# A vision tower on one core: value rows sent through HBM, constants and expert weights reordered, the last tiles placed without a fetch

## The chip, the cores and the metric

The kernel runs on one core of a Trainium2 chip. The metric is the device time of one execution in microseconds, the median of several runs. A core has five engines that work beside each other, each through its own list of instructions in order: TensorE (PE, with its weight loads PEld), VectorE (DVE), ScalarE (ACT), GpSimd (POOL) and SyncE (SP). Engines wait for each other by semaphores that are written by hand here. Transfers are issued by SP, ACT and POOL, and run on 16 DMA engines.

## The reference

64 images of 3 x 96 x 96 become 36 tokens of 256 numbers each. Then comes one attention layer (16 heads of 16 channels) with a layernorm, and one block with grouped attention (8 key and value heads, rotary positions, causal mask), a second root-mean-square norm, and a mixture of 8 experts of which each token takes 2, with a layernorm at the end. All is float32.

```python
h = tok(x)                                     # patches @ W + b + pos
h = layernorm(h + attn(h))                     # 16 heads, softmax over 36 tokens of one image
# in the block:
h1 = rmsnorm(x, ln1_w)                         # q, k, v, rope, causal softmax
x = x + ao @ wo
h2 = rmsnorm(x, ln2_w)
probs = softmax(h2 @ router_w); topv, topi = top_k(probs, 2); weights = topv / sum(topv)
act = silu(h2 @ w_gate[e]) * (h2 @ w_up[e]) * weights[e]
out = layernorm(x + sum over e of act @ w_down[e])
```

## The kernel before, in words

**Attention stage.** Three images make a group of 108 rows, 22 groups in all, the last with one image. The work is a pipeline written out by hand: in step s of 27, group s is in layer 0 (lag 0), group s-1 finishes layer 0 (lag 1), group s-2 starts layer 1 (lag 2), and so on to lag 5. Every engine has a `body(s, par, step)` that lists its share of a step in a fixed order, with `live(step, lag)` to leave out what has no group. Steps 0 to 5 are written out, steps 6 to 19 are a loop of two steps a turn, and steps 20 to 26 (the drain, from `LOOP_END`) are written out again.

For the product of weights with values, each layer l needs the value rows of an image on other partitions and three times over. ACT copies the values from PSUM to `vs[l]` (L526 for layer 0, L544 for layer 1), SP spreads them with 9 transfers of 36 x 256 into `vrep[l]` (`spread_v`, L300; both sides are in SBUF), and POOL multiplies them with a mask into `vx[l]` (`expand_v`, L352). `expand_v(0, s+1)` stands late in step s, `expand_v(1, s-2)` early in the next step, ahead of `low_x(0)` (L359). TensorE's `project_v` waits for that `low_x`, the low part of the transposed input: products that need float32 are made of three products of high and low parts, and POOL makes the low parts. In step 1 POOL also makes the low parts of five weights (L409), whose high parts ACT makes at the end of that step (L562).

**Start.** SP issues the first patches, the tokenizer's weights, the second patches, then half of the constants; ACT issues the other half. All engines wait for `consts_loaded` ahead of step 0 and for `late_loaded` ahead of step 1.

**Expert weights.** The weights of expert 0 and 1 (2688 KB each) are loaded into `raw[0]` and `raw[1]` during the drain, in eight pieces of 672 KB that POOL issues in steps 20 to 24 (L421). POOL's scatters of token rows to the experts' regions (L387) and the zero rows (L426) are in the same queue. ACT splits expert 0 as soon as it has come and the attention is over.

**Expert stage.** 43 tiles of 128 rows, each of one expert, run through TensorE. ACT copies each result to `yb` (L1152), SP stores it (L1035), POOL fetches it again (`fetch`, L1099) and places it by an indirect transfer in `yk` (`place`, L1112). `place(j)` first does `fetch(j + 2)`. Only tile 42 is placed straight from `yb`.

**End.** When all tiles are placed, POOL loads the rows in 18 transfers (L1132), TensorE adds them in PSUM to the residual (L1363; the residual's part is added first), VectorE takes the statistics of nine batches and refines the inverse root (`statistics`, `refine`), ACT writes the normalized rows and SP stores them.

```python
def place(j, i, at):
    if at is None or at + 2 < TILES:
        fetch(j + 2, (i + 2) % 4, None if at is None else at + 2)
    pool.wait_ge(idx_ready, alone(pool, j + 1))
```

Of the kernel before, what the change touches and what calls it, by code (L numbers as in the profile page):

```python
# [57 lines left out]
PIECES = 4  # L58
PIECE = EXPERT_COLS // PIECES
WEIGHT_PIECES = {}  # L60
for i, at in enumerate((0, 1, 2, 2, 3, 3, 4, 4)):
    WEIGHT_PIECES.setdefault(LOOP_END + at, []).append((i // PIECES, i % PIECES))
assert PIECE * PIECES == EXPERT_COLS


def program(nc, patches, tok_w, tok_b, pos, a_wqk, a_wv, a_wo, b_wqk, b_wv, b_wo, ln1, ln2, router,
# [9 lines left out]
    yk = nc.dram_tensor("token_rows_out", [2 * TOKENS, DIM], f32, kind="Internal").ap()  # L76
    residual = nc.dram_tensor("residual", [GROUPS * ROWS, DIM], f32, kind="Internal").ap()

    ctx = ExitStack()
    with ctx:  # L80
# [30 lines left out]
        names = ("x_t", "xt", "qk", "v", "qm", "kx", "vs", "vrep", "vx", "s", "mx", "z", "e", "ri",  # L111
# [35 lines left out]
        y_in = [sem(f"y_in{i}") for i in range(3)]  # L147
# [72 lines left out]
        def early(*free):  # L220
            n = 1
            for f in free:
# [35 lines left out]
        late_consts = [(wo[0], a_wo), (win[0:ROWS], window), (wqk[1], b_wqk), (wv[1], b_wv), (ln1c[:], ln1),  # L258
                       (cosT, rope_cos), (sinT, rope_sin), (hm4b, headmask4b), (rotm, rotate), (wo[1], b_wo), (cau[0:ROWS], causal),
                       (ln2w[0:ROWS], ln2), (routw, router), (rb[:], region_base),  # L260
# [4 lines left out]
        def steps(eng, body):  # L265

            for s in range(PEEL):
                if s == 1:
                    eng.wait_ge(late_loaded, 16 * len(late_consts))
# [10 lines left out]

        def live(step, lag):

            return step is None or lag <= step < GROUPS + lag
# [4 lines left out]
        def attention_sp(sp):  # L288
            sp.dma_start(pat[0], patches[:, 0:1].rearrange("p o (t r) -> p (o t) r", r=ROWS)).then_inc(pat_loaded[0], 16)
            sp.dma_start(tokw, tok_w).then_inc(tokw_loaded, 16)  # L290
            sp.dma_start(pat[1], patches[:, 1:2].rearrange("p o (t r) -> p (o t) r", r=ROWS)).then_inc(pat_loaded[1], 16)
            for dst, src in consts[0::2]:
                sp.dma_start(dst, src).then_inc(consts_loaded, 16)
            for dst, src in late_consts[0::2]:
                sp.dma_start(dst, src).then_inc(late_loaded, 16)

            def spread_v(l):
                for h in range(3):
                    for b in range(IPG):
                        sp.dma_start(vrep[l][SEQ * h:SEQ * (h + 1), b],  # L300
                                     vs[l][SEQ * b:SEQ * (b + 1)]).then_inc(AB[l]["vrep"], 16)

            def body(s, par, step):
# [8 lines left out]
                if live(step, 0):  # L312
# [3 lines left out]
                    spread_v(0)  # L316
                if live(step, 2):
# [4 lines left out]
                    spread_v(1)  # L322
# [8 lines left out]
        def attention_pool(pool):  # L331
# [14 lines left out]
            def expand_v(l, n):  # L346

                pool.wait_ge(AB[l]["vrep"], 144 * n)
                if past(n - 1):
# [5 lines left out]
                                ALU.mult).then_inc(AB[l]["vx"], 1)  # L355

# [8 lines left out]
            def body(s, par, step):  # L365
# [48 lines left out]
                if step == LOOP_END:  # L414
                    pool.wait_ge(AB[0]["v"], 3)
                    pool.wait_ge(AB[1]["v"], 1)
                    pool.wait_ge(AB[0]["y"], 2)
                    pool.wait_ge(pat_low, len(to_split))
# [11 lines left out]
        def attention_act(act):  # L430
            for dst, src in consts[1::2]:
                act.dma_start(dst, src).then_inc(consts_loaded, 16)
            for dst, src in late_consts[1::2]:
# [62 lines left out]
            def body(s, par, step):  # L496
# [25 lines left out]
                if live(step, 0):  # L522
                    if past(s):
                        act.wait_ge(AB[0]["vrep"], 144 * s)
# [15 lines left out]
                if live(step, 2):  # L540
                    if past(s - 2):
                        act.wait_ge(AB[1]["vrep"], 144 * s - 288)
# [14 lines left out]
                if live(step, 1):  # L557
                    copy_ot(0, Lb[0], s)
                if step == 1:
                    act.wait_ge(ln_folded, 2 * KT)  # L560
                    for w, w_parts in to_split:
                        A.activation(w_parts[0][:], w, ACT.Copy).then_inc(pat_high, 1)  # L562
# [20 lines left out]
        def attention_dve(dve):  # L583
# [64 lines left out]
            def body(s, par, step):  # L648
                rows = last_rows(step, 4)
                nR = s - 3  # L650
                if step == 1:
                    for t in range(KT):
                        V.tensor_scalar(wqk[1][:, t], wqk[1][:, t], ln1c[:, t:t + 1], None, ALU.mult).then_inc(ln_folded, 1)
                        V.tensor_scalar(wv[1][:, t], wv[1][:, t], ln1c[:, t:t + 1], None, ALU.mult).then_inc(ln_folded, 1)
# [12 lines left out]
                if live(step, 0):  # L667
                    dve.wait_ge(embedded, s + 1)
                    V.tensor_tensor(xa[par][0:ROWS], Lb[3][0:ROWS, 0:DIM], posb[0:ROWS], ALU.add).then_inc(x_ready, 1)
                if live(step, 2):  # L670
# [307 lines left out]
        rows_in = y_in + y_placed + y_fetched[0:2]  # L978
# [479 lines left out]
```

## Time and profile before

| | us |
|---|---|
| runs: median (lowest to highest) | 911.93 (909.96 to 912.16) |
| the profiled execution: its own time | 912.74 |
| its span in the profile | 911.0 |
| TensorE busy | 830.6 (91%) |
| POOL busy | 533.5 (59%) |
| VectorE busy | 523.2 (57%) |
| ScalarE busy | 349.9 (38%) |

The span runs from the first to the last instruction; the 1.7 us around it belong to the execution too. Of the span, the attention loop takes from about 100 to 415 us, the drain to 499, the experts from 510 to 876, and the final sums the rest. The chain of work that ended last is TensorE for 79%; SP's issues are 5% of it, waits of no shown cause 5%, transfers 4%. Busy shares are means over these stages, so each is read by itself. In a row of the timeline the brackets at the end tell how long the engine was idle ahead of the instruction, and what ended that; a tile that is named `work` is one of many that lie in one large buffer.

### The profile page before, as it was taken

The page shows a single profiled execution, that of the slowest core. Times are in us where ns is not written, and L with a number is a line of the kernel's source. Part 1 is how long each engine was busy: PE and PEld are TensorE (multiplying, and loading weights), DVE is VectorE, ACT ScalarE, POOL GpSimd, SP SyncE. Part 2 cuts the span into 40 slices and gives each one's busy share as a digit, 9 for nine tenths or more (in the row PEclk, how much of TensorE's full clock was granted, in tenths as well). Part 3 has the DMA queues.
Part 4 walks back from the last instruction along what each step waited for, and adds up shares of the span by engine and source line. Part 5 has one row for each costly group of instructions (what it writes and reads, how often), then busy time and mean ns, then how long its engine had stood idle before and what let it go on. Part 6 is the DMA issues. An engine that isn't in the chain of part 4 may idle for free.

```text
span 911.0 us, 20636 instructions
## 1 busy us (share of the span) xinstructions
PE 830.6 (91%) x6131; PEld 753.8 (83%) x6132; DVE 523.2 (57%) x1435; ACT 349.9 (38%) x942; POOL 533.5 (59%) x510
## 2 busy tenths in 40 slices
PE   5779999999999999999763599999999999999986
PEld 4668998999989999998653499999999999999952
DVE  1456667777677776775654554545545554545527
ACT  1434565656656566654444211111121111112115
POOL 2354565666665766655565698644647377784151
PEclk8889999999999999999895699999999999999998
DMA  6111222222222222212253634314140134443137
GB/s 206 44 46 52 57 76 66 67 66 78 66 72 65 67 78 61 76 51 84 71 175 103 200 145 156 145 39 150 35 153 26 35 126 156 138 152 93 58 92 248
DMA packets 61654, 88.23 MB, mean 97 GB/s; under 512 B 19477, under 2 KB 49482, under 8 KB 60852
## 3 DMA queue, kind: packets, MB, share of 16 engines
q1 hardware_dynamic: 47904, 41.26, 16.1%
q0 software_dynamic: 11216, 45.02, 14.6%
q10 hardware_dynamic: 2500, 1.52, 0.6%
q8 instruction: 17, 0.28, 0.1%
q14 instruction: 17, 0.14, 0.1%
HBM read 51.27 MB, written 22.80 MB: 81 GB/s over the span
## 4 chain that ended last, share of the span: by engine, by line
PE 79%; SPq 5%; issue 5%; DMA 4%; DVE 3%; POOL 3%; ACT 1%; ACTq 0%; POOLq 0%; DVEq 0%
PE L L788 7%; PE X L1294 5%; PE Y L813 4%; PE X L1295 4%; PE X L1296 4%; SPq L300 4%; PE L L1296 4%; PE L L1295 4%; PE L L1294 4%; PE X L813 4%; PE L L1318 4%; PE L L765 4%; PE Y L1295 3%; PE Y L1294 3%; PE Y L1296 3%
## 5 line engine op out<-in xcount | busy, mean ns | idle before, releaser
L1224 DVE CAST act_high<-L 128x512 fp32r<-128x512 f32 x86 | 53.7, 624 | 167.0 <-PE L L1318 167.0
L1069 POOL TENSOR_TENSOR w_high<-raw,nil 128x5376 fp32r<-128x5376 f32 x7 | 64.0, 9148 | 76.3 <-PE L L1296 76.3
L363 POOL TENSOR_TENSOR ot_low<-work,ot_high 128x216 fp32r<-128x216 f32 x44 | 24.9, 566 | 126.5 <-ACT ot_high L493 126.5
L1294 PE MATMUL L<-w_high,act_high 128*128 x301 | 92.0, 306 | 0.0
L352 POOL TENSOR_TENSOR work<-work 108x768 f32<-108x768 f32 x44 | 69.2, 1574 | 37.5 <-DMA work<-work 36.3
L1296 PE MATMUL L<-w_high,act_low 128*128 x301 | 85.4, 284 | 0.0
L788 PE MATMUL L<-work 128*128 128x108 f32 x616 | 81.1, 285 | 4.4 <-ACT xt_high L463 3.0
L1295 PE MATMUL L<-w_low,act_high 128*128 x301 | 85.0, 283 | 0.0
L1071 POOL TENSOR_TENSOR w_low<-raw,w_high 128x5376 fp32r<-128x5376 f32 x7 | 82.8, 11824 | 0.5
L788 PEld LDWEIGHTS L<-work 128*128 128x128 f32 x616 | 75.5, 199 | 8.6 <-ACT xt_high L463 6.2
L1145 ACT ACTIVATE sg<-Y 128x384 f32<-128x384 f32 x43 | 21.1, 491 | 148.4 <-PE Y L1296 148.4
L1294 PE MATMUL X<-w_high,xhigh 128*128 x172 | 68.8, 400 | 1.3 <-DVE xlow L1226 1.2
L1295 PE MATMUL X<-w_low,xhigh 128*128 x172 | 68.3, 397 | 0.0
L1296 PE MATMUL X<-w_high,xlow 128*128 x172 | 67.9, 395 | 0.0
L1145 ACT ACTIVATE sg<-X 128x512 f32<-128x512 f32 x43 | 25.8, 599 | 96.6 <-PE X L1296 96.6
L1294 PE MATMUL Y<-w_high,xhigh 128*128 x172 | 61.5, 358 | 0.0
L1295 PE MATMUL Y<-w_low,xhigh 128*128 x172 | 58.2, 338 | 0.0
L1296 PE MATMUL Y<-w_high,xlow 128*128 x172 | 58.0, 337 | 0.0
L1294 PEld LDWEIGHTS L<-w_high,act_high 128*128 128x128 f32 x301 | 57.6, 191 | 0.1
L1295 PEld LDWEIGHTS L<-w_low,act_high 128*128 128x128 f32 x301 | 57.6, 191 | 0.0
L1296 PEld LDWEIGHTS L<-w_high,act_low 128*128 128x128 f32 x301 | 57.3, 190 | 0.0
L1112 POOL DMA_INDIRECT token_rows_out<-yt,cidx x42 | 43.1, 1026 | 22.2 <-issue 10.9
(229 smaller groups left out, 2396.4 us busy)
## 6 DMA issues: line engine op xcount, KB each, us to landing
raw<-in_expert_w POOLq DMA_DIRECT2D x6, 2688.0 KB, 9.1
work<-work SPq DMA_DIRECT2D x396, 36.0 KB
work<-in_patches SPq DMA_DIRECT2D x22, 324.0 KB, 3.1
xa<-expert_rows_in SPq DMA_DIRECT2D x43, 128.0 KB, 2.1
raw<-in_expert_w POOLq DMA_DIRECT2D x8, 672.0 KB, 5.9
yt<-expert_rows_out POOLq DMA_DIRECT2D x42, 128.0 KB, 2.4
raw<-token_rows_out POOLq DMA_DIRECT2D x18, 256.0 KB, 4.6
expert_rows_out<-rr SPq DMA_DIRECT2D x22, 128.0 KB, 1.7
```

The source lines that it names most:

```text
L300: sp.dma_start(vrep[l][SEQ * h:SEQ * (h + 1), b], vs[l][SEQ * b:SEQ * (b + 1)]).then_inc(AB[l]["vrep"], 16)
L352: P.tensor_tensor(vx[l][0:ROWS].rearrange("p b (h d) -> p b h d", d=VW)[:, :, :, 0:HD], vrep[l][0:ROWS].rearrange("p b (h d) -> p b h d", ...
L788: last = T.matmul(qk_bank[:, j * ROWS:(j + 1) * ROWS], wqk[l][:, t, j * 128:(j + 1) * 128], xt[l][:, t, 0:ROWS], start=t == 0, stop=t == K ...
L813: last = T.matmul(ps[0:ROWS, r, t * 144:(t + 1) * 144], qm[l][64 * r:64 * r + 64, t, b], keys[64 * r:64 * r + 64, :, SEQ * b:SEQ * (b + 1) ...
L1069: P.tensor_tensor(h, raw[e % RAW][:], nil[:].to_broadcast([128, EXPERT_COLS]), ALU.add).then_inc(high_part, 1)
L1071: P.tensor_tensor(l, raw[e % RAW][:], h, ALU.subtract).then_inc(experts_ready, 1)
L1112: P.indirect_dma_start(yk, bass.IndirectOffsetOnAxis(cidx[i][:, 0:1], 0), src, None, bounds_check=2 * TOKENS - 1, oob_is_err=False)\
L1145: A.activation(sgb[h][:], S[h][:, 0, 0:HALF[h]], ACT.Silu).then_inc(sg[h], 1)
L1224: V.tensor_copy(high, src).then_inc(high_done, 1)
L1294: T.matmul(ps, x[0], w_high, start=start, stop=False)
L1295: T.matmul(ps, x[0], w_low, start=False, stop=False)
L1296: return T.matmul(ps, x[1], w_high, start=False, stop=stop)
```

## The change

It has seven parts:

1. `spread_v` stores the value rows of a group to a buffer in HBM (`value_rows`), SP waits for that, and three loads of 36 x 3 x 256 take the place of the nine transfers. ACT may overwrite `vs` as soon as the store is done. In the last group only one image is moved.
2. The tokenizer's weights are issued first on ACT; on SP all constants come first, then SP waits for them, and only then come the second patches and eight late weights. The 15 other late constants are all on ACT.
3. The high and low parts of the tokenizer's weights and of layer 0's value weights are made in step 0 in place of step 1.
4. VectorE folds `ln1` into layer 1's weights behind `xa` in step 1, not ahead of it.
5. The two first experts' weights are loaded whole, both in step 24, behind the last `expand_v(1)` and ahead of the subtraction of the maximum.
6. Tiles 41 and 42 are placed from `yb`; tile 41 is not fetched again.
7. `refine` has 5 operations for a batch and `statistics` none of its own: the variance and the epsilon are added in the first of the five.

```diff
         def attention_sp(sp):
             sp.dma_start(pat[0], patches[:, 0:1].rearrange("p o (t r) -> p (o t) r", r=ROWS)).then_inc(pat_loaded[0], 16)
-            sp.dma_start(tokw, tok_w).then_inc(tokw_loaded, 16)
-            sp.dma_start(pat[1], patches[:, 1:2].rearrange("p o (t r) -> p (o t) r", r=ROWS)).then_inc(pat_loaded[1], 16)
             for dst, src in consts[0::2]:
                 sp.dma_start(dst, src).then_inc(consts_loaded, 16)
-            for dst, src in late_consts[0::2]:
+            sp.wait_ge(consts_loaded, 16 * len(consts))
+            sp.dma_start(pat[1], patches[:, 1:2].rearrange("p o (t r) -> p (o t) r", r=ROWS)).then_inc(pat_loaded[1], 16)
+            for dst, src in late_weights:
                 sp.dma_start(dst, src).then_inc(late_loaded, 16)

-            def spread_v(l):
+            def spread_v(l, n, images):
+                sp.dma_start(value_rows[l][0:images * SEQ], vs[l][0:images * SEQ]).then_inc(AB[l]["v_out"], 16)
+                sp.wait_ge(AB[l]["v_out"], 16 * n)
                 for h in range(3):
-                    for b in range(IPG):
-                        sp.dma_start(vrep[l][SEQ * h:SEQ * (h + 1), b],
-                                     vs[l][SEQ * b:SEQ * (b + 1)]).then_inc(AB[l]["vrep"], 16)
+                    sp.dma_start(vrep[l][SEQ * h:SEQ * (h + 1), 0:images],
+                                 value_rows[l][0:images * SEQ].rearrange("(b k) d -> k b d", k=SEQ)).then_inc(AB[l]["vrep"], 16)
...
                 if live(step, 3):
                     expand_v(1, s - 2)
+                if step == GROUPS + 2:
+                    pool.wait_ge(AB[0]["v"], 3)
+                    pool.wait_ge(AB[1]["v"], 1)
+                    pool.wait_ge(AB[0]["y"], 2)
+                    pool.wait_ge(pat_low, len(to_split))
+                    for e in range(RAW):
+                        pool.dma_start(raw[e][:], expert_w[:, e]).then_inc(expert_loaded[e], 16)
                 if live(step, 0):
                     low_x(0, s + 1)
+                if step == 0:
+                    pool.wait_ge(tokw_loaded, 16)
+                    low_weights(0, 2)
...
                 if step == 1:
-                    pool.wait_ge(tokw_loaded, 16)
-                    for i, (w, w_parts) in enumerate(to_split):
-                        pool.wait_ge(pat_high, i + 1)
-                        P.tensor_tensor(w_parts[1][:], w, w_parts[0][:], ALU.subtract).then_inc(pat_low, 1)
+                    low_weights(2, len(to_split))
...
-                for e, piece in WEIGHT_PIECES.get(step, ()):
-                    col = slice(piece * PIECE, (piece + 1) * PIECE)
-                    pool.dma_start(raw[e][:, col], expert_w[:, e, col]).then_inc(expert_loaded[e], 16)
...
         def attention_act(act):
+            act.dma_start(tokw, tok_w).then_inc(tokw_loaded, 16)
             for dst, src in consts[1::2]:
                 act.dma_start(dst, src).then_inc(consts_loaded, 16)
-            for dst, src in late_consts[1::2]:
+            for dst, src in late_consts:
                 act.dma_start(dst, src).then_inc(late_loaded, 16)
...
-                    if at == TILES - 1:
+                    if at is not None and at >= TILES - 2:
                         pool.wait_ge(dw_loaded[par], 8 * j + 16 - 8 * par)
                         P.tensor_copy(cidx[i][:], dw[:, row_of(j, at), 0]).then_inc(idx_ready, 1)
                         return
...
-                    if at == TILES - 1:
-                        pool.wait_ge(y_copied, TILES)
+                    if at is not None and at >= TILES - 2:
+                        pool.wait_ge(y_copied, at + 1)
                         src = yb[at % 2][:]
...
-                    V.tensor_scalar(ve[:, b], mvs[:, b, :, 1:2], LN_EPS, None, ALU.add).then_inc(refined, 1)
...
-                    V.tensor_tensor(t, y, y, ALU.mult).then_inc(refined, 1)
+                    V.scalar_tensor_tensor(u, mvs[:, b, :, 1:2], LN_EPS, y, ALU.add, ALU.mult).then_inc(refined, 1)
                     dve.wait_ge(refined, n + 1)
-                    V.tensor_tensor(t, t, v, ALU.mult).then_inc(refined, 1)
+                    V.tensor_tensor(t, u, y, ALU.mult).then_inc(refined, 1)
```

How the order of instructions changes, at three places. SP in the attention loop, one step, before and in the change (`work<-work` is a spread from `vs` to `vrep`):

```order
L307 REGISTER_ALU
L310 ISA
L310 DMA work<-in_patches 128x648
L300 DMA work<-work 36x256 x18
L325 ISA
L325 DMA residual<-res 108x256
```

```order
L310 DMA work<-in_patches 128x648
L313 REGISTER_ALU
L297 DMA value_rows<-work 108x256
L298 REGISTER_ALU
L300 DMA work<-value_rows 36x3x256 x3
L155 REGISTER_ALU x2
L297 DMA value_rows<-work 108x256
L298 REGISTER_ALU
L300 DMA work<-value_rows 36x3x256 x3
```

Eighteen transfers became two stores and six loads; each store has a wait behind it.

POOL in step 24 of the drain, before and in the change (`raw<-in_expert_w` are the expert weights, `expert_rows_in<-h` the scatters):

```order
L352 TENSOR_TENSOR work<-work 108x48x16
L378 TENSOR_TENSOR work<-work,mx 108x576
L387 DMA expert_rows_in<-h_0_1,slot 20352x258
L387 DMA expert_rows_in<-h_1_1,slot 20352x258
L396 TENSOR_TENSOR res<-rr,hc 108x256
L421 DMA raw<-in_expert_w 128x1344 x2
L426 DMA expert_rows_in<-zero 128x258
```

```order
L352 TENSOR_TENSOR work<-work 108x48x16
L386 DMA raw<-in_expert_w 128x5376 x2
L394 TENSOR_TENSOR work<-work,mx 108x576
L403 DMA expert_rows_in<-h_0_1,slot 20352x258
L403 DMA expert_rows_in<-h_1_1,slot 20352x258
L412 TENSOR_TENSOR res<-rr,hc 108x256
L431 DMA expert_rows_in<-zero 128x258
```

The last two pieces stood behind the scatters of this step; the two whole loads stand ahead of them, and the pieces of steps 20 to 23 are gone.

POOL in steps 0 and 1, before and in the change (`a_` in the waits is layer 0; L409 and L361 make low parts of weights):

```order
L359 TENSOR_TENSOR xt_low<-work,xt_high 128x216 [waits a_xt]
L352 TENSOR_TENSOR work<-work 108x48x16 [waits a_vrep]
L359 TENSOR_TENSOR xt_low<-work,xt_high 128x216 [waits a_xt,late_loaded]
L363 TENSOR_TENSOR ot_low<-work,ot_high 128x216 [waits a_ot]
L352 TENSOR_TENSOR work<-work 108x48x16 [waits a_o,a_vrep]
L409 TENSOR_TENSOR tokw_low<-raw,tokw_high 128x1536 [waits pat_high,tokw_loaded]
L409 TENSOR_TENSOR wv_low<-raw,wv_high 128x512 [waits pat_high]
```

```order
L365 TENSOR_TENSOR xt_low<-work,xt_high 128x216 [waits a_xt]
L361 TENSOR_TENSOR tokw_low<-raw,tokw_high 128x1536 [waits pat_high,tokw_loaded]
L361 TENSOR_TENSOR wv_low<-raw,wv_high 128x512 [waits pat_high]
L352 TENSOR_TENSOR work<-work 108x48x16 [waits a_vrep]
L365 TENSOR_TENSOR xt_low<-work,xt_high 128x216 [waits a_xt,late_loaded]
L369 TENSOR_TENSOR ot_low<-work,ot_high 128x216 [waits a_ot]
L352 TENSOR_TENSOR work<-work 108x48x16 [waits a_o,a_vrep]
```

Two of the five low parts moved from behind step 1's expansion to ahead of step 0's.

## Rows read from the trace of the kernel before

**Rows 1.** Windows: stretch, length, busy time by engine, PEclk granted clock, DMA share, GB/s

```profile
52.00:56.00 4.00, 4.00 (x21) 3.79 (x20) 1.06 (x1) 2.08 (x6) 0.57 (x1) 0.57 0.08 21
150.00:200.00 50.00, 48.81 (x448) 45.76 (x447) 34.43 (x110) 31.19 (x94) 31.39 (x37) 1.00 0.24 67
421.00:425.00 4.00, 3.75 (x20) 3.75 (x21) 0.71 (x4) 1.98 (x7) 3.50 (x5) 0.57 0.09 26
445.00:451.00 6.00, 5.31 (x25) 5.31 (x26) 0.59 (x2) 1.88 (x6) 4.13 (x5) 0.51 0.13 37
```

**Rows 2.** Timeline of SP and POOL, a loop step: start, length, instruction, idle before

```profile
132.69 13.92 SPq L300 DMA_DIRECT2D work<-work  x18
...
148.50 1.50 POOL L352 TENSOR_TENSOR work<-work 108x768 f32<-108x768 f32 x1 [0.98 <-DMA work<-work]
```

**Rows 3.** Timeline of POOL, PE and DVE, drain

```profile
419.18 1.49 POOL L352 TENSOR_TENSOR work<-work 108x768 f32<-108x768 f32 x1 [3.35 <-DMA work<-work]
...
421.25 0.55 PE L765 MATMUL L<-wv_high,xt_high 128*108 128x256 f32 x1 [1.82 <-POOL xt_low L359]
...
442.32 1.49 POOL L352 TENSOR_TENSOR work<-work 108x768 f32<-108x768 f32 x1 [3.63 <-DMA work<-work]
...
445.69 0.55 PE L765 MATMUL L<-wv_high,xt_high 128*108 128x256 f32 x1 [3.21 <-POOL xt_low L359]
...
477.50 1.49 POOL L352 TENSOR_TENSOR work<-work 108x768 f32<-108x768 f32 x1 [3.75 <-DMA work<-work]
...
495.07 0.47 DVE L708 SCALAR_TENSOR_TENSOR h<-rr,nrm,work 36x256 f32<-36x256 f32 x1
```

**Rows 4.** Source lines L325, L1035, L1059, L1099: issue ns, landing us (min/median/max)

```profile
L325 SPq DMA_DIRECT2D residual<-res x22: 304/372/792, 107.9 to 494.7; - x22
...
DMA to landing us min/median/max: 1.7/1.7/6.9
...
DMA to landing us min/median/max: 8.9/9.1/10.6
...
DMA to landing us min/median/max: 2.2/2.4/10.6
```

**Rows 5.** Timeline of DVE and PE, start

```profile
6.92 5.14 PE L773 MATMUL L<-raw,work 128*108 128x256 f32 x12 [6.92 <-DMA raw<-in_tok_w]
...
12.93 0.42 DVE L589 TENSOR_TENSOR work<-work 108x256 f32<-108x256 f32 x1 [11.77 <-DMA base_row<-in_base_rows]
...
13.80 0.42 DVE L669 TENSOR_TENSOR xa<-L,work 108x256 f32<-108x256 f32 x1
...
15.51 3.75 PE L788 MATMUL L<-work 128*128 128x108 f32 x16 [0.76 <-ACT xt_high L463]
```

**Rows 6.** Timeline of POOL, DVE and PE, steps 0 to 2; source line L409

```profile
29.75 1.50 POOL L352 TENSOR_TENSOR work<-work 108x768 f32<-108x768 f32 x1 [13.65 <-DMA work<-work]
...
46.31 4.52 DVE L628 TENSOR_SCALAR pair_m<-pair_s,mv 108x2 f32<-108x2 f32 x1
...
49.27 1.55 POOL L412 TENSOR_TENSOR pat_low<-work,pat_high 128x648 fp32r<-128x648 f32 x1
...
51.53 0.40 PE L779 MATMUL L<-ident,hb 108*128 108x108 f32 x2 [2.59 <-ACT hb L511]
...
L409 POOL TENSOR_TENSOR wv_low<-raw,wv_high x2: 1267/1269/1271, 44.4 to 46.8; 128x512 fp32r<-128x512 f32 x2
...
L409 POOL TENSOR_TENSOR tokw_low<-raw,tokw_high x1: 3445/3445/3445, 41.0 to 41.0; 128x1536 fp32r<-128x1536 f32 x1
```

**Rows 7.** Timeline of POOL and PE, end

```profile
874.15 0.55 POOL L1099 DMA_DIRECT2D yt<-expert_rows_out  x1 [5.94 <-DMA expert_rows_out<-hc]
...
876.01 0.33 SPq L1035 DMA_DIRECT2D expert_rows_out<-rr  x1
...
879.08 0.97 POOL L1112 DMA_INDIRECT token_rows_out<-rr,cidx  x1 [0.30 <-issue]
...
885.58 5.30 PE L1363 MATMUL X<-raw,ident 128*128 128x512 f32 x8 [2.35 <-DMA raw<-token_rows_out]
```

More of the change, by code:

```diff
@@ L76, in program @@
     yk = nc.dram_tensor("token_rows_out", [2 * TOKENS, DIM], f32, kind="Internal").ap()
+    value_rows = [nc.dram_tensor(f"value_rows{l}", [ROWS, DIM], f32, kind="Internal").ap() for l in range(2)]
     residual = nc.dram_tensor("residual", [GROUPS * ROWS, DIM], f32, kind="Internal").ap()
@@ L146, in program @@
         dw_loaded = [sem(f"dw_loaded{i}") for i in range(2)]
-        y_in = [sem(f"y_in{i}") for i in range(3)]
+        y_in = [sem("y_in")]
         spare_zeroed, base_loaded, rows_ready = (sem(n) for n in ("spare_zeroed", "base_loaded", "rows_ready"))
@@ L257, in program @@
                   (eio[:], expert_iota), (base_row[:], base_rows)]
[L258 to L260 removed]
+        late_weights = [(wo[0], a_wo), (wqk[1], b_wqk), (wv[1], b_wv), (cosT, rope_cos), (sinT, rope_sin), (rotm, rotate),
+                        (wo[1], b_wo), (ln2w[0:ROWS], ln2)]
+        late_consts = [(win[0:ROWS], window), (ln1c[:], ln1), (hm4b, headmask4b), (cau[0:ROWS], causal),
+                       (routw, router), (rb[:], region_base),
                        (thr[:], thresholds), (tid[:], tile_ids), (bef[:], before), (cstep[:], col_step),
@@ L279, in split_count, with images @@
             return g - EMBED_FIRST + 1 + len(to_split)
+        def images(step, lag):
+            return LAST_ROWS // SEQ if step == GROUPS - 1 + lag else IPG
         def live(step, lag):
@@ L315, in body @@
                         sp.wait_ge(AB[0]["vx"], s)
-                    spread_v(0)
+                    spread_v(0, s + 1, images(step, 0))
                 if live(step, 2):
@@ L321, in body @@
                         sp.wait_ge(AB[1]["vx"], before_it)
-                    spread_v(1)
+                    spread_v(1, now, images(step, 2))
                 if live(step, 4):
@@ L355, in expand_v, with low_weights @@
                                 ALU.mult).then_inc(AB[l]["vx"], 1)
+            def low_weights(first, end):
+                for i in range(first, end):
+                    w, w_parts = to_split[i]
+                    pool.wait_ge(pat_high, i + 1)
+                    P.tensor_tensor(w_parts[1][:], w, w_parts[0][:], ALU.subtract).then_inc(pat_low, 1)
             def low_x(l, n):
@@ L558, in body @@
                     copy_ot(0, Lb[0], s)
+                if step == 0:
+                    act.wait_ge(tokw_loaded, 16)
                 if step == 1:
                     act.wait_ge(ln_folded, 2 * KT)
-                    for w, w_parts in to_split:
-                        A.activation(w_parts[0][:], w, ACT.Copy).then_inc(pat_high, 1)
+                for w, w_parts in {0: to_split[:2], 1: to_split[2:]}.get(step, ()):
+                    A.activation(w_parts[0][:], w, ACT.Copy).then_inc(pat_high, 1)
                 if step is None or EMBED_FIRST <= step + 2 < GROUPS:
@@ L650, in body @@
                 nR = s - 3
[L651 to L654, printed above, removed]
                 if live(step, 2):
@@ L669, in body @@
                     V.tensor_tensor(xa[par][0:ROWS], Lb[3][0:ROWS, 0:DIM], posb[0:ROWS], ALU.add).then_inc(x_ready, 1)
+                if step == 1:
+                    for t in range(KT):
+                        V.tensor_scalar(wqk[1][:, t], wqk[1][:, t], ln1c[:, t:t + 1], None, ALU.mult).then_inc(ln_folded, 1)
+                        V.tensor_scalar(wv[1][:, t], wv[1][:, t], ln1c[:, t:t + 1], None, ALU.mult).then_inc(ln_folded, 1)
                 if live(step, 2):
@@ L977, in program @@
         assert BATCHES * 2 == OUT_TILES
-        rows_in = y_in + y_placed + y_fetched[0:2]
-        rows_in_first = [0] * 3 + [16 * ((TILES - 1 - i) // 4 + 1) for i in range(4)] + [16 * ((TILES - 1 - i) // 4 + (i < (TILES - 1) % 4)) for i in range(2)]
+        rows_in = y_in + y_placed + y_fetched
+        rows_in_first = [0] + [16 * ((TILES - 1 - i) // 4 + 1) for i in range(4)] + [16 * ((TILES - 3 - i) // 4 + 1) for i in range(4)]
         yrow = raw[1][:, 0:YRING * 4 * DIM].rearrange("p (i k g d) -> p i k g d", i=YRING, k=2, d=DIM)
@@ L982, in program @@
         stats, mvs = sb("stats", [128, BATCHES, 2, 6]), sb("mvs", [128, BATCHES, 2, 2])
-        lnv, root, ve, tq, uq, inv, off = (sb(n, [128, BATCHES, 2, 1]) for n in ("lnv", "root", "ve", "tq", "uq", "inv", "off"))
+        lnv, root, tq, uq, inv, off = (sb(n, [128, BATCHES, 2, 1]) for n in ("lnv", "root", "tq", "uq", "inv", "off"))
         cidx = [sb(f"cidx{i}", [128, 1], u32) for i in range(4)]
```

36 lines of the change are left out of this document (13 added, 23 removed).

## The prediction

> **What bounds the kernel now.** I read the windows first, then the order of time on each engine at the four places that the change touches, then the landing times of the transfers. In the attention loop the windows show TensorE busy 48.81 of 50 us at the full clock [rows 1]: nothing that only shortens a wait of another engine gains there. The spread of the value rows is long but hidden. SP issues 18 transfers in a row, 13.92 us, and POOL's second expansion then waits 0.98 us for the last of them, while TensorE does not wait [rows 2]. The same chain is not hidden in the drain (steps 20 to 24), when the expert weights share the DMA engines: POOL waits 3.35, 3.63 and 3.75 us for value rows, and TensorE waits behind it 1.82 and 3.21 us for the low part of x [rows 3]. After such waits TensorE's granted clock is 0.57 and 0.51, the 1.2 GHz level, for the next 4 and 6 us [rows 1]. The start and the end have waits of their own [rows 5, 6, 7]. The experts' stage between them is not touched.
>
> **Part by part.** Sums are against the profiled execution, 912.74 us, which lies 0.81 above the median of the three runs.
>
> *The spread, in the loop: 0.* Nine issues go, 0.77 us each from one start to the next (13.92/18). In their place come one store, a wait for it, and three loads. The store is priced by the expert rows' store, 1.7 us to land [rows 4], plus a third of a microsecond of issue. An issue of 36 partitions by three rows is not in the trace: 0.77 us if the cost goes by partitions, 2.3 if it goes by rows of 1 KB. I take 0.77, because the residual's 108 rows are issued in 0.372 us [rows 4], so rows are not what it goes by. A last load lands in about 2.4 us, as a row fetch does [rows 4]. One spread is then 0.4 + 1.7 + 2.3 = 4.4 us on SP, two are 8.8, and the second lands at 132.7 + 8.8 + 2.4 = 143.9, if its own copy is there in time, against 148.50 [rows 2]. POOL's 0.98 us goes. TensorE gets nothing of it, as it is busy. What is queued behind the new wait on SP are the second spread, the residual store and the next patches; 4.4 us are freed for them.
>
> The Trainium skill (DMA: Bandwidth & Descriptors, section "Anatomy of one DMA") speaks against a trip through HBM: each transfer has a fixed cost of about 2 us, most of it the receipt, heaviest for HBM. By it store and load cost an estimated 2.25 us each beside issue, 0.4 us more a spread than by my rows, and the sum would still be 892, for the loop has 3 us left.
>
> *The start: 1.7 us.* The first product runs from 6.92 us and takes 5.14, so it ends at 12.06. The constants' wait ends at 12.93, and xa follows at 13.80 behind four small setup operations [rows 5]. Now the second patch block and 1.65 MB of weights come behind the constants, so that, by the sizes in the lists, about 2.3 MB are ahead of or beside the last constant in place of some 3.5. Constants then land about a third earlier, near 9 to 10 (an estimate), and xa starts when the product ends, 12.1: 1.7 us. Fifteen small constants move to ACT's issue list and keep it busy some 3 us longer; ACT is first needed near 13, for the transposes of xa. Ends: 0 if these small transfers hold the constants back, and 4.3 if TensorE, idle for half a microsecond and no longer 2.3, comes to the full clock before step 0's projections, which took 3.75 us [rows 5].
>
> *Splitting weights in steps 0 and 1: 4.2 us.* In step 1 POOL runs five low parts back to back (3.45 and four of 1.27 us), then the patches' low part, to 50.82 us. A VectorE operation of two columns that starts at 46.31 takes 4.52 us, and ends when POOL's run does. TensorE waits for it 2.59 us [rows 6] and is then busy for 4.00 us at a granted clock of 0.57 [rows 1]: at 1.00 that is 2.3, so up to 1.7, of which I count 1.6. With the two largest low parts in step 0, POOL's run is 4.7 us shorter and over before 46.3. Cover: in step 0 POOL has a wait of 13.65 us for value rows [rows 6], where 4.7 us fit. What is late next: the folds of ln1, moved behind xa, and the two masks behind them, may meet POOL's run; up to 1 us. Ends 2.6 (the clock falls anyway, or the masks come late) and 4.5.
>
> *Expert weights behind the last expansion: 10.1 us.* No weights cross the value rows in steps 20 to 23, and the spread is shorter, so rows are there before POOL asks. In step 21 TensorE's 1.82 us go and 1.6 of the slow stretch behind it (3.75 us of work at 0.57). In step 22 it is 3.21 and 2.3 (5.31 at 0.51, less what waits for ACT anyway) [rows 1, 3]. Of step 23's and 24's waits, 3.75 for the longest [rows 3], I take 1.6, under half, since scores and maxima come at about the same time. The price: two loads of 2688 KB are issued together near 476 on the old clock. One alone lands in 9.1 us [rows 4], so both by some 494, and ScalarE wants the first only near 498. Behind them in POOL's queue are the scatters of that step, for which VectorE's last normalization, at 495.07 [rows 3], waits: 0.4 us lost. 3.4 + 5.5 + 1.6 - 0.4 = 10.1; ends 6 (waits go, the clock stays low) and 11.5.
>
> *The last two tiles and the final normalization: 3.9 us.* POOL's fetch of tile 41 waits 5.94 us for its store, and holds up the placing of 39 to 42. The last placing starts at 879.08, though its rows were copied at 876.01. Now it starts at 876.3: 2.8 us. TensorE is then not idle for 2.35 us before the sums, and need not take 5.30 us for its first eight [rows 7]; but transfers and products of the later batches nearly fill this stage, so I add only 1.1 for that and for the operation less that VectorE does in each of nine batches. Ends 2.5 and 4.6.
>
> Sum: 1.7 + 4.2 + 10.1 + 3.9 = 19.9; 912.74 - 19.9 = 892.8, and 892.0 on the level of the median.
>
> **Rivals.** *The spread gets slower* (slower than before). SP's wait for its own store is in series, twice a step. It decides when an issue of 36 x 3 rows costs more than 1.4 us: 132.7 + 2 x (0.4 + 1.7 + 3 x 1.4) + 2.4 is 147.7, where POOL asks now. At 2.3 us rows come 5.4 us late, in each of 16 loop steps: 86 us on, with nothing gained in the drain and 9.8 elsewhere: 988. For it: 36 rows cost more to issue now (0.77) than 108. Against: 0.372 for those 108 [rows 4]. 0.04.
>
> *The scatters wait behind the weights.* A row fetch issued just behind the 2304 KB residual load landed after 10.6 us in place of 2.4 [rows 4], so POOL's queue is worked in order. At 10.6 us a load the scatter lands 3.3 us after it is wanted, and all behind it is late: 895.3. The Trainium skill (same page, "Queues, rings and completion order") says the same: each engine takes the descriptors of a ring in order. By that rule, the fetch agrees. 0.15.
>
> *The drain's waits are replaced.* Its chain goes through ScalarE and VectorE too, and may end 4 us earlier only: 898. For it: TensorE waits in steps 23 to 26 for operations that no transfer holds. Against: in steps 21 and 22 POOL's wait is right ahead of TensorE's. 0.13.
>
> *The clock comes up early at the start, and stays up at the end.* All upper ends of start and end: 888. For it: idle times under 0.8 us in the loop leave it at 1.00. 0.08.
>
> **How the numbers follow.** The forecast, 892, has 0.60. All lower ends together give 901, all upper ends 887; with a little for the parts I hold for nothing the range is 885 to 902, which takes in three of the rivals. 0.3%, 2.7 us, is about what a measurement of this kernel can tell from no change. Faster: 0.94, from all cases but the first rival less a rest; same: 0.02; slower: 0.04.
>
> **What would show it.** Right: loop steps of about 19.2 us as before; store and loads of a spread landing 4.4 + 2.4 us after its start; no POOL wait for value rows above 1 us after step 3; TensorE without its waits of 1.82 and 3.21 us and at clock 1.00 through step 22; xa near 12.1 us; no VectorE operation of 4.5 us in step 2; the last placing 0.3 us after the last copy. Wrong: an issue of the new loads over 1.4 us, a loop step over 19.3, VectorE waiting for scatters in step 25, or constants landing after 12 us.

## The result, and the profile after

The changed kernel takes 890.20 us (median of four runs, 889.61 to 892.28); the kernel before, on the same chip, 912.04. The ratio is 0.9765, 95% interval 0.9739 to 0.9792. The forecast was 892.0, range 885 to 902. The profiled execution has a span of 888.2 us for 911.0, 22.8 less. Cut at six events that stand in both timelines (in brackets), the difference lies here (xa is the input of layer 0, which VectorE writes once for each group; h is the normalized input of the experts):

| stretch (ends with) | before | changed | gain | forecast |
|---|---|---|---|---|
| start (first xa) | 13.80 | 11.77 | 2.03 | 1.7 |
| steps 0 to 2 (fourth xa) | 54.50 | 48.68 | 5.82 | 4.2 |
| steps 3 to 20 (xa of step 21) | 345.70 | 344.63 | 1.07 | 0 |
| drain (ScalarE's first split of expert 0) | 84.14 | 73.91 | 10.23 | 10.1 |
| experts (first product of the final sums) | 377.98 | 378.34 | -0.36 | 0 |
| final sums (VectorE's last offset) | 31.23 | 27.20 | 4.03 | 3.9 |

Windows of the changed kernel (columns as in [rows 1]): step 0, step 2, a loop stretch, and three of the drain. The first of these goes from the xa of step 21 to the normalized h of step 22; the others, here called step 22 and step 23, go from one normalized h to the next.

```profile
11.77:24.21 12.44, 11.00 (x58) 8.86 (x58) 3.00 (x5) 4.31 (x8) 3.90 (x2) 0.73 0.68 225
...
43.42:60.45 17.03, 13.79 (x109) 12.13 (x110) 7.92 (x23) 7.22 (x18) 6.35 (x9) 1.00 0.32 92
150.00:200.00 50.00, 49.20 (x459) 46.10 (x458) 36.06 (x120) 30.29 (x92) 33.42 (x37) 1.00 0.27 78
405.08:430.16 25.08, 22.56 (x209) 20.63 (x208) 17.57 (x63) 15.39 (x48) 15.88 (x20) 1.00 0.16 49
430.16:446.63 16.47, 13.19 (x102) 12.08 (x101) 10.74 (x38) 8.76 (x29) 9.50 (x13) 0.90 0.19 56
446.63:461.53 14.90, 10.10 (x65) 8.75 (x64) 7.35 (x25) 5.85 (x19) 9.90 (x13) 0.72 0.39 134
```

Step 2 and the stretch of step 21 are at the full clock, where [rows 1] show 0.57 for 4 us of each. The loop is as full as before. Steps 22 and 23 are still in part at 1.2 GHz.

SP in one loop step, timeline of the changed kernel, for the 13.92 us of [rows 2]:

```profile
143.14 0.31 SPq L297 DMA_DIRECT2D value_rows<-work  x1
145.01 1.17 SPq L300 DMA_DIRECT2D work<-value_rows  x3
147.62 0.30 SPq L297 DMA_DIRECT2D value_rows<-work  x1
149.47 1.14 SPq L300 DMA_DIRECT2D work<-value_rows  x3
```

A spread holds SP for 3.04 us (143.14 to 146.18), of which 1.56 are the wait for the store. One load costs 0.39 to issue, half of the 0.77 that I took. POOL's expansions of layer 1 in steps 22 and 24 no longer wait ([rows 3]: 3.63 and 3.75), and the weights are issued behind the second:

```profile
426.11 1.50 POOL L352 TENSOR_TENSOR work<-work 108x768 f32<-108x768 f32 x1
...
455.36 1.48 POOL L352 TENSOR_TENSOR work<-work 108x768 f32<-108x768 f32 x1
456.79 1.16 POOL L386 DMA_DIRECT2D raw<-in_expert_w  x2
```

TensorE's waits of 1.82 and 3.21 us [rows 3] are gone as well. The longest left in steps 21 and 22 is one of 2.00 us, which the kernel before has too (ended at 456.37):

```profile
438.14 0.37 PE L773 MATMUL L<-wo_high,ot_high 128*108 128x256 f32 x1 [2.00 <-POOL ot_low L369]
```

VectorE's start and step 2, and the scatters by source line (duration, then issue to landing):

```profile
10.89 0.43 DVE L597 TENSOR_TENSOR work<-work 108x256 f32<-108x256 f32 x1 [9.73 <-DMA base_row<-in_base_rows]
...
11.77 0.42 DVE L673 TENSOR_TENSOR xa<-L,work 108x256 f32<-108x256 f32 x1
...
44.53 0.23 DVE L636 TENSOR_SCALAR pair_m<-pair_s,mv 108x2 f32<-108x2 f32 x1
```

```profile
L403 POOL DMA_INDIRECT expert_rows_in<-h,slot x44: 896/1014/1197, 105.4 to 481.5; - x44
...
DMA to landing us min/median/max: 2.6/3.0/12.7
```

The constants land at 10.89 in place of 12.93 [rows 5]. The operation of two columns that took 4.52 [rows 6] takes 0.23. A scatter behind the two whole loads now lands after 12.7 us, where 3.0 was the longest before. At the end the last placing starts 0.72 us behind the first product of the sums, and not 2.96 as before (879.08, [rows 7], less 876.12):

```profile
858.05 0.97 POOL L1120 DMA_INDIRECT token_rows_out<-rr,cidx  x1 [3.13 <-ACT rr L1160]
...
857.33 1.95 PE L1371 MATMUL X<-raw,ident 128*128 128x512 f32 x4 [0.71 <-ACT rr L1160]
...
864.54 1.98 PE L1371 MATMUL X<-raw,ident 128*128 128x512 f32 x4
```

### The profile page after: what moved, and what is told of

Read it like the earlier page. It is cut to its first block, busy times and chain, and to the rows that moved or that the text cites. A ratio compares the mean times of both kernels' runs of the same rounds, so it can differ in the third digit from the quotient of the medians.

```text
span 888.2 us, 20437 instructions
## 1 busy us (share of the span) xinstructions
PE 821.7 (93%) x6131; PEld 746.6 (84%) x6132; DVE 516.5 (58%) x1426; ACT 349.7 (39%) x942; POOL 529.5 (60%) x503
## 4 chain that ended last, share of the span: by engine, by line
PE 50%; issue 22%; POOL 21%; DMA 2%; DVE 2%; ACT 1%; SPq 1%; POOLq 0%; ACTq 0%; DVEq 0%
PE X L1302 5%; PE X L1303 5%; PE X L1304 4%; POOL expert_rows_in L403 4%; PE L L1304 4%; PE L L1302 4%; PE L L1303 4%; POOL work L352 4%; PE L L1326 4%; PE Y L1303 3%; PE Y L1304 3%; PE Y L1302 3%; POOL pat_low L425 3%; POOL work L394 2%; POOL work L419 2%
## 5 line engine op out<-in xcount | busy, mean ns | idle before, releaser
L1234 DVE TENSOR_TENSOR act_low<-L,act_high 128x512 fp32r<-128x512 f32 x86 | 53.7, 624 | 3.0
```

Of the source, the lines that this page charges most:

```text
L1234: V.tensor_tensor(low, src, high, ALU.subtract).then_inc(low_done, 1)
```

## The experiments

A term whose sum comes out right can still have the wrong cause: in the drain the spread and the weights changed together. The first four runs make it a table of two by two.

**Direct spread in the changed kernel** (`a_direct_spread`).

```diff
-            def spread_v(l, n, images):
-                sp.dma_start(value_rows[l]...
-                sp.wait_ge(AB[l]["v_out"], 16 * n)
-                for h in range(3):
-                    sp.dma_start(vrep[l][SEQ * h:SEQ * (h + 1), 0:images], value_rows[l]...
+            def spread_v(l):
+                for h in range(3):
+                    for b in range(IPG):
+                        sp.dma_start(vrep[l][SEQ * h:SEQ * (h + 1), b], vs[l][SEQ * b:SEQ * (b + 1)])...
```

> The changed kernel with one part undone: nine direct transfers per spread again, everything else as changed. Three theories of the drain's 10.2 us. Weights: the expert pieces beside the value rows made them late; with the pieces gone the direct spread is nearly enough, 891 to 893 us (0.9 us from steps 4 to 7, under 2 from the drain, whose row slack was about 3 us). Spread: the 18 issues in a row made the rows late, and 6 us or more come back, 896 to 900. Either one alone is enough: 891, the drain's steps as in the changed kernel.

**Pieces in the changed kernel** (`a_weight_pieces`).

```diff
-                if step == GROUPS + 2:
...
-                    for e in range(RAW):
-                        pool.dma_start(raw[e][:], expert_w[:, e]).then_inc(expert_loaded[e], 16)
...
+                for e, piece in WEIGHT_PIECES.get(step, ()):
+                    col = slice(piece * PIECE, (piece + 1) * PIECE)
+                    pool.dma_start(raw[e][:, col], expert_w[:, e, col]).then_inc(expert_loaded[e], 16)
```

> The changed kernel with one part undone: the eight pieces of expert weights again in steps 20 to 24, the value rows still through HBM. Weights theory: store and loads land late beside the pieces, POOL waits again, 895 to 899 us. Spread theory: rows are early enough even so, 892 at most. Either one alone is enough: 891, at most 1 us lost.

**The kernel before with only the spread through HBM** (`b_hbm_spread`), **and with only the weights whole in step 24** (`b_weights_late`): the same two edits the other way round, on the other kernel.

> The kernel before with only the value rows sent through HBM (two semaphores of the last sums are saved to make room, which changes no work). Weights theory: a gain of 1 to 4 us, 908 to 911. Spread theory: a gain of 8 us or more, 901 to 904. Either one alone: 901 to 903, as much as the drain can give.

> The kernel before with only the expert weights loaded whole behind the last expansion of step 24, the nine direct transfers kept. Weights theory: a gain of 8 to 10 us, 902 to 904. Spread theory: 1 to 3 us, 909 to 911. Either one alone: 901 to 903.

Time with its ratio to the kernel before, and the drain in each trace (from the xa of step 21 to the first split):

| | weights in pieces | weights whole, in step 24 |
|---|---|---|
| before, direct spread | 912 us; drain 84.14 | 904.92, 0.9928 (0.9901 to 0.9955); drain 75.76 |
| before, through HBM | 896.71, 0.9834 (0.9794 to 0.9875); drain 72.65 | not run |
| changed, direct spread | not run | 894.75, 0.9814 (0.9773 to 0.9855); drain 76.09 |
| changed, through HBM | 890.18, 0.9762 (0.9723 to 0.9800); drain 72.37 | 890.20, 0.9765 (0.9739 to 0.9792); drain 73.91 |

Either edit alone takes away most of the drain's waits: 11.5 us for the spread (84.14 - 72.65), 8.4 for the weights (84.14 - 75.76). Once the spread is short, moving the weights gives nothing. POOL's expansions of layer 1 in steps 21 to 23 show why, first of `b_hbm_spread` (HBM, pieces), then of `a_direct_spread` (direct, whole):

```profile
411.79 1.49 POOL L357 TENSOR_TENSOR work<-work 108x768 f32<-108x768 f32 x1
...
431.02 1.50 POOL L357 TENSOR_TENSOR work<-work 108x768 f32<-108x768 f32 x1
...
447.22 1.49 POOL L357 TENSOR_TENSOR work<-work 108x768 f32<-108x768 f32 x1
```

```profile
407.53 1.50 POOL L351 TENSOR_TENSOR work<-work 108x768 f32<-108x768 f32 x1 [1.15 <-DMA work<-work]
...
427.83 1.50 POOL L351 TENSOR_TENSOR work<-work 108x768 f32<-108x768 f32 x1 [2.22 <-DMA work<-work]
...
444.50 1.50 POOL L351 TENSOR_TENSOR work<-work 108x768 f32<-108x768 f32 x1 [0.92 <-DMA work<-work]
```

With pieces beside them, rows through HBM come in time; without pieces, the direct rows are still late by up to 2.22 us. The theory "weights" falls: beside a spread through HBM the pieces cost nothing. "Either one alone" is the nearest, but three of its four numbers missed. `a_direct_spread` took 894.75 us for 891, and `b_weights_late` 904.92 for 901 to 903: with the weights moved and the spread direct, the drain stays 2.2 us (76.09 - 73.91) and 3.1 us (75.76 - 72.65) longer than with the spread through HBM. `b_hbm_spread` took 896.71 for 901 to 903, since the spread helps outside the drain too. It gave the 1.07 us of steps 3 to 20 (1.03 in `b_hbm_spread`; -0.30 with the direct spread) and part of step 2 (below).

**The changed kernel again, and the pieces again**, beside each other.

> The changed kernel once more, unchanged, to see how far one execution's trace can be compared with another's. Chance theory: after TensorE's waits of about 2 us at the start and in the drain the granted clock falls in one execution and not in another, so steps 0 to 2 and 22 to 24 come out 1 to 2 us longer or shorter than in the first trace while the loop steps agree within 0.05 us. Rival, fixed: the clock falls at the same places as in the first trace, and all steps agree within 0.3 us. Median near 890 in both.

> The changed kernel with the weights in eight pieces in steps 20 to 24, timed beside the changed kernel itself. Theory: once the spread is short the move of the weights is worth nothing, within 0.2 per cent of the changed kernel. Rival, a price: the scatters and the order behind the two whole loads cost 1.5 us, and the pieces are faster by that, near 888.5. Rival, a gain: the pieces cost 2 us or more, 892 or above.

890.55 us, 0.9776 (0.9752 to 0.9801), and 890.13, 0.9767 (0.9744 to 0.9789): no difference that can be told. The second trace of the changed kernel, step 0 and step 23:

```profile
11.70:22.80 11.10, 9.66 (x58) 7.52 (x58) 3.00 (x5) 4.34 (x8) 3.57 (x2) 0.85 0.75 247
...
444.70:459.07 14.37, 9.00 (x65) 7.92 (x64) 7.26 (x24) 5.90 (x19) 9.78 (x13) 0.85 0.36 115
```

Step 0 took 12.44 us at 0.73 in the first execution and 11.10 at 0.85 here; step 23 14.90 at 0.72, and 14.37 at 0.85. The chance theory holds at the start and in step 23; from step 2 to 20 each step agrees within 0.03. In step 22, 16.47 and 16.42, it was the same twice. But in the two traces with pieces, where the first steps have the same instructions, step 0 took 10.34 and 10.35 us at 1.00, and step 2 18.66 and 18.67 for 17.03. So one trace measures such a stretch to no better than 2 us.

**All five weights split in step 1** (`a_splits_step1`). ACT's high parts go back to step 1 as well.

```diff
-                if step == 0:
-                    pool.wait_ge(tokw_loaded, 16)
-                    low_weights(0, 2)
...
-                    low_weights(2, len(to_split))
+                    pool.wait_ge(tokw_loaded, 16)
+                    low_weights(0, len(to_split))
```

> The changed kernel with all five weights split in step 1 again; the value rows through HBM and the order of the start stay. Theory: POOL's long run is back beside step 2, VectorE's operation of two columns takes 3 us or more again and TensorE waits 1.3 to 2.6 us for it, with slow clock behind it: 891.5 to 895. Rival: with the value rows early POOL's run is over in time, nothing waits, 890 to 891.

892.94 us, 0.9791 (0.9763 to 0.9819): 2.4 above the changed kernel, though the intervals overlap. The trace is clear. In its timeline the long operation and TensorE's wait are back, beside POOL's run:

```profile
42.71 4.20 DVE L633 TENSOR_SCALAR pair_m<-pair_s,mv 108x2 f32<-108x2 f32 x1
...
42.88 1.27 POOL L361 TENSOR_TENSOR wv_low<-raw,wv_high 128x512 fp32r<-128x512 f32 x1
44.11 1.27 POOL L361 TENSOR_TENSOR wo_low<-raw,wo_high 128x512 fp32r<-128x512 f32 x1
45.34 1.55 POOL L423 TENSOR_TENSOR pat_low<-work,pat_high 128x648 fp32r<-128x648 f32 x1
...
47.60 0.41 PE L784 MATMUL L<-ident,hb 108*128 108x108 f32 x2 [2.28 <-ACT hb L515]
```

Step 2 (41.60 to 64.42) takes 22.82 us at a clock of 0.85, for 17.03 in the changed kernel and 23.09 before. In `b_hbm_spread`, whose splits are in step 1, the operation takes 3.18 and TensorE waits 1.25. There POOL's expansion ahead of the run has lost its wait (1.28 us in the kernel before), and the run starts 1.36 us earlier.

**The old order of the start** (`a_start_order`): the lists of SP and ACT as in the kernel before.

> The changed kernel with the old order of the transfers at the start. Theory: the constants land 2 us later, the first xa of layer 0 starts near 13.8 in place of 11.8 us, and the time is 892 (891 to 893.5). Rival: the start is not what the order sets, xa stays under 12.5 us and the time at 890.

The first xa is at 13.68 again, 1.91 later. The time, 891.74 us, 0.9782 (0.9757 to 0.9807), is 1.2 above; the intervals overlap, so the runs alone do not settle it.

**Tile 41 fetched again** (`a_fetch_41`), by this edit at two places.

```diff
-                    if at is not None and at >= TILES - 2:
+                    if at == TILES - 1:
```

> The changed kernel with tile 41 stored and fetched again before it is placed; tile 42 stays unfetched, the refinement stays at five operations. Theory: the last placing starts about 3 us behind the last copy in place of 0.7, and the time is 892 to 893 (2 to 3 us lost). Rival, hidden: the sums' transfers take what placing gives, 890 to 891.

The last placing is 4.43 us behind the first product of the sums (861.98 less 857.55) in place of 0.72, more than the 3 us that were expected, and TensorE waits 3.68 us for the rows. The final sums take 33.94 us in this trace for 27.20, but that execution is the slowest of the six (896.89 us). The median is 891.83, and its ratio, 0.9771 (0.9744 to 0.9798), lies between the changed kernel's two: the runs by themselves show no loss.

**Products that fill TensorE's waits.** In the traces the clock falls behind waits of TensorE, as behind those of 1.82, 1.92, 2.59 and 3.21 us in the kernel before, but not behind every one. So these two runs keep the waits and take away the idleness; nothing reads the results.

```diff
+            def fill(n, w, bank=X):
+                for _ in range(n):
+                    T.matmul(bank[0:ROWS, 0, 0:256], w[:, 0, 0:ROWS], w[:, 1, 0:256], start=True, stop=True)
...
+                    if early:
+                        fill(6 if step == 1 else 5, wqk[0])
                     transpose_o(0, Lb[0], s)
```

> The changed kernel with 21 products of 128 x 256 more on TensorE, whose results nothing reads: 4 behind the first patches' product, 2 ahead of each of the first three layer 0 projections, 6 and 5 ahead of the transposes of step 1 and 2 that wait 2.49 and 1.93 us. They fill waits and shorten none. Theory, that the clock falls behind TensorE's idle time: it stays at 1.00 through steps 0 to 2, these take about 46 us from the first xa to the fourth in place of 46.9 to 48.7, and the time is 1 to 3 us below the changed kernel, 887 to 889.5. Rival, that the clock falls from a cause of its own: the same slow stretches, and the fillers add up to 3 us, 891 to 893.

> As c_fill_start, with 22 fillers more in steps 23 to 26 ahead of the waits of 1.3 to 2.8 us of the drain. Theory: the clock is over 0.8 there in place of 0.50, step 23 and 24 (from one normalized h to the next) take 13.9 and 14 us or less, and 1 to 3 us more are gained, 885 to 888. Rival, that the drain's chain is the other engines' and not TensorE's: the clock comes up and the time does not move from c_fill_start's. Rival, fillers late: they run past the waits' ends and cost 1 to 3 us.

`c_fill_start`: 886.03 us, 0.9713 (0.9687 to 0.9738), 4.2 and 4.5 below the two medians of the changed kernel, whose intervals it just does not touch (0.9738 for 0.9739), and more than was expected. Steps 0 to 2 of its trace:

```profile
11.86:22.20 10.34, 9.20 (x64) 6.98 (x62) 3.00 (x5) 4.17 (x8) 4.36 (x3) 1.00 0.77 251
22.20:38.31 16.11, 14.66 (x98) 11.95 (x98) 7.59 (x19) 7.00 (x16) 8.12 (x8) 1.00 0.21 62
38.31:55.38 17.07, 16.50 (x123) 14.50 (x124) 9.33 (x23) 7.44 (x18) 8.54 (x10) 1.00 0.32 92
```

The clock is 1.00 throughout, and the three steps take 43.52 us for 48.68 and 46.87 in the two traces of the changed kernel. So the low clock of these steps belongs to TensorE's idle time. The Trainium skill (TensorE: Matmul & The Clock Gate, section "What's actually happening") says that the clock follows how busy TensorE has been of late; by that rule such products should hold it up, and the trace agrees. `c_fill_all`: 887.51, 0.9729 (0.9702 to 0.9757), no better. Its windows of steps 23 and 24, VectorE's last normalization in the timeline, and the scatters by source line:

```profile
442.34:455.07 12.73, 10.91 (x83) 8.96 (x81) 7.02 (x25) 5.87 (x19) 9.09 (x13) 1.00 0.29 84
455.07:470.87 15.80, 8.91 (x54) 6.87 (x54) 4.79 (x19) 4.45 (x16) 7.05 (x10) 0.98 0.96 380
```

```profile
470.87 0.48 DVE L716 SCALAR_TENSOR_TENSOR h<-rr,nrm,work 36x256 f32<-36x256 f32 x1 [4.17 <-DMA expert_rows_in<-h,slot]
```

```profile
DMA to landing us min/median/max: 2.7/3.0/14.6
```

Step 23 is 1.6 to 2.2 us shorter at the full clock. Step 24 gives it back: VectorE waits 4.17 us for a scatter that stands behind the whole loads. That is the rival of the scatters, hidden in the changed kernel by its slower drain. The Trainium skill (DMA: Bandwidth & Descriptors, section "Queues, rings and completion order") has each engine take a ring's descriptors in order; a landing of 14.6 us behind the loads, for a median of 3.0, agrees. The DMA engines were also busy for 0.96 of that step; how much of the landing is the queue's order and how much their load, these runs do not tell apart.

> As c_fill_all, with the expert weights in eight pieces in steps 20 to 24 again. In c_fill_all VectorE's last normalization waited 4.17 us for a scatter that was issued behind the two whole loads and landed after up to 13.0 us. Theory, that the queue behind the whole loads is the bound once TensorE is fast: scatters land within 4.5 us, that wait goes, ScalarE's first split of expert 0 starts 3 to 4 us earlier than 473.9, and the time is 883 to 885.5. Rival, that the chain then waits elsewhere: the wait goes and the time stays at 887.

(The 13.0 us in this text is from the trace of `c_fill_start`; `c_fill_all` had 14.6.) The edit is the second diff above on top of `c_fill_all`: 884.52 us, 0.9696 (0.9670 to 0.9721). The wait is gone and the longest landing is 4.6:

```profile
443.83:456.62 12.79, 10.93 (x83) 9.03 (x81) 6.96 (x25) 5.99 (x19) 9.47 (x13) 1.00 0.48 158
456.62:470.53 13.91, 11.76 (x54) 9.33 (x54) 4.87 (x20) 4.22 (x15) 7.33 (x12) 0.75 0.45 146
```

```profile
DMA to landing us min/median/max: 2.7/2.9/4.6
```

It is the fastest of all, though its interval touches those of `c_fill_start` and `c_fill_all`. Its first split of expert 0 starts at 473.38, only 0.56 earlier than in `c_fill_all`: step 24 is 1.9 us shorter, but step 22 is 1.5 us longer, as a wait of 2.00 us there, which no filler covers, was followed by low clock here (17.86 us for 16.35) and not in `c_fill_all`. So the place of the split, expected 3 to 4 us earlier, was missed; the time was met.

## Why the prediction was right, and where it was not

- **The spread in the loop: 0.** Right from step 8 on: a loop step takes 19.18 us as before. In steps 4, 6 and 7 the shorter spread gave 1.05. The issue cost that decided the slower rival was 0.39, far from its point of 1.4, and SP waited 1.56 us for the store, under the 1.7 that I took and the 2.25 estimated beside it.
- **The start: 1.7.** 2.03, and undoing the order takes 1.91 of it back. The number was near, but the wait that ends last was not the one I named: the first product ended at 10.69 us (6.30 + 4.39), not at 12.06, and the constants, which landed at 10.89 and not near 9 to 10, still set when xa starts. The full clock that I kept for the upper end came in some executions only: step 0 was at 0.73 and 0.85 in the two traces of this kernel, and at 1.00 in the two with pieces.
- **Splitting weights: 4.2.** The mechanism was right, as undoing it showed, and the size in this trace was 5.8. The term that made the difference is "so up to 1.7, of which I count 1.6": I priced one stretch of low clock. Behind the later wait of that step there was a second one. That wait is still there (1.92 us before, ended at 61.12; 1.93 now, ended at 54.89), and this time it cost nothing. In the two traces with pieces it did cost, and step 2 gained 4.4 us (23.09 - 18.66), near the forecast; `a_splits_step1`, where it cost too, is 4.2 us above them (22.82 - 18.66). The windows behind the wait, before, changed, and changed with pieces (`a_weight_pieces`, where it ended at 51.90):

```profile
63.00:67.00 4.00, 4.00 (x20) 3.20 (x17) 2.37 (x5) 0.69 (x1) 3.68 (x3) 0.60 0.18 47
```

```profile
55.00:59.00 4.00, 4.00 (x38) 3.53 (x38) 2.39 (x6) 1.35 (x4) 2.96 (x4) 1.00 0.56 167
```

```profile
52.00:56.00 4.00, 4.00 (x29) 3.31 (x30) 1.56 (x5) 1.22 (x3) 2.96 (x4) 0.66 0.57 169
```

  The split is not the only way to this gain: the spread alone brought step 2 to 20.12 us in `b_hbm_spread`, 3.0 less than before, and the other parts without the spread to 17.02 in `a_direct_spread`.

- **"Expert weights behind the last expansion: 10.1 us."** This is the step that failed. The drain gained 10.2, but it did not need the weights' move for that: with the value rows through HBM it gains 11.5 to 11.9 while the pieces stay where they were (drains of 72.65, 72.37 and 72.22 us). I had named the shorter spread in passing, priced it by the loop alone, where it is hidden, and put the drain's waits down to the transfers beside it. Those do make a direct spread later: the weights' move would have been worth 8.4 by itself. It is worth nothing after the spread. A row spoke against the weights as the only cause: in [rows 2] two spreads hold SP for 13.92 us with no weights near. And with the weights moved away, POOL still waits 1.15, 2.22 and 0.92 us for direct rows in the drain. That it does so because the drain's steps are shorter than the loop's is argued, not shown. The sign of a clock at 1.00 through step 22 failed too: it was 0.90 over that step in both traces.
- **The price of 0.4 for the scatters.** The queue behaved as the rival said, with 12.7 us to land; but VectorE did not come to wait for it in this kernel (its last normalization starts at 475.92 with no wait). With the faster drain of `c_fill_all` it did, for 4.17.
- **The end: 3.9.** 4.03 in this trace. In the ten traces with this tail the stretch takes 27.2 to 29.8 us, in the three with the old one 30.6 to 31.2: 2.6 us between their means. So 3.9 was high, and this trace a good one. The placing's share was over-sized: the last placing starts 0.86 us behind the end of the last copy (858.05 less 857.19) and not 0.3, which is 2.2 us earlier than before and not 2.8. VectorE's batch follows the one before by 1.74 us in place of 1.95; what that gives by itself was not run, nor were the later folds of `ln1` undone alone.

That the total came out near the forecast is in part luck. The weights alone give the drain 8.4 us and the spread alone 11.5; the two together gave 10.2 in this trace and 10.8 in the second (a drain of 73.31), and that this is close to the 10.1 put down to the weights is chance. The trace gained 2.9 us more than the sum's 19.9, of which 1.6 are step 2 and 1.1 the early loop steps; the median of the runs is 1.8 below the forecast.

## What to carry to other kernels

A chain that the steady loop hides can be the bound in the drain, where steps are shorter: price it in both places, and don't charge its wait to the traffic beside it until one has been tried without the other. What a wait of TensorE costs is the wait plus a stretch of low clock that comes in one execution and not in the next; such a term belongs in the range, and a few products that nothing reads can take the chance out of it. A large load that is issued ahead of small transfers in the same queue is paid for only when the work behind it becomes fast enough to ask.

## What the runs showed that I had not expected

- The same wait of TensorE, 1.92 or 1.93 us in step 2, was followed by a granted clock of 0.60 in the kernel before, 0.66 and 0.67 in the two traces with pieces, and 1.00 in both of the changed one. The wait of 2.00 us in step 22 was followed by 0.90 over that step in both executions of the changed kernel, and by 1.00 in both with pieces and in `a_splits_step1`, which has the whole loads. What decides stays open.
- In `a_splits_step1` VectorE's operation of two columns, with both inputs in SBUF (`pair_s` and `mv`), was held for 4.20 us across the starts of three POOL instructions, and ended at 46.91, as the third did (46.89). Four operations of its size just ahead of it, each with an operand in the PSUM tile L, took 0.15 to 0.17 beside the same run. The Trainium skill (SBUF — State Buffer, section "SBUF: two separate sides") names operations with two inputs in SBUF among those that contend with POOL for a port, and there the row agrees; it has the port held for the whole of one instruction, and there the row differs: three more of POOL's instructions started while VectorE waited. The measurement decides; that the port is what held the operation, no run here isolates.
- Storing the rows to HBM and loading them again, with a wait between, holds SP for 3.04 us, less than half of the 6.96 (13.92/2) of nine transfers from SBUF to SBUF.
